# Attention scores: two full passes and a pair of half-array matmuls in place of four full passes

## The chip, the cores and the metric

The kernel runs on all 8 NeuronCores of one Trainium2 chip. Each core computes one image of the batch, with no traffic between cores. The metric is the device time in microseconds (us) of the slowest core.

## What is computed

Two attention layers follow each other on an image `x` of 512 channels and 1024 positions. Cut to what matters, a layer is:

```python
xn = group_norm(x) * w + b                        # 32 groups of 16 channels
q, k, v = Wq @ xn + bq, Wk @ xn + bk, Wv @ xn + bv   # 8 heads of 64 channels
attn = softmax((q.T @ k) * 64 ** -0.5, axis=-1)   # per head, 1024 x 1024
x = x + Wp @ (attn @ v.T).T + bp
```

## The kernel before

All work of a core is in `attention_blocks`. TensorE multiplies in `float32r`, a rounded form of float32, and precision comes from splitting: an operand is written as a high part (rounded) and a low part (what is left), and products of parts are added up in PSUM. For the projections three products are taken (high by high, high by low, low by high; `TERMS`, line 65).

A layer is worked through in 64 *row blocks* `g` (`G = HEADS * QT`): 8 heads by 8 blocks of 128 query rows. For each block TensorE forms the scores against all 1024 key positions (`scores`, line 779: two PSUM banks of 512 columns in `ps_s`, four banks in all, so that two blocks alternate). VectorE takes the row maximum (line 614), ScalarE the exponential with the row sum (line 453), VectorE the reciprocal (line 620), GpSimd scales the probabilities (line 349). Three blocks later (`LAG = 3`) TensorE transposes the probabilities in eight pieces into `ps_t` (`transpose`, line 802; matmuls at line 815), ScalarE copies the high part out (line 464), VectorE the low part (line 626). After every four blocks TensorE multiplies the transposed probabilities with the values (`probs_v`, line 819): eight full passes for the high part (line 833) and eight matmuls for the low part (line 839), which use the 128 columns of the array in two halves of 64, one for even and one for odd key tiles; ScalarE copies the result out (lines 474 and 476), and VectorE adds the two halves (line 636).

Between these, the projection of the query and key of a later head goes on in pieces of three matmuls per block (`project_qk`, line 724; matmuls at line 735), half a head (512 positions) in four blocks. In the last blocks of a layer pieces of the output projection stand there (`project_out`, line 845; matmuls at line 878). The order on each engine is written out by hand: on TensorE, each block is transposes, scores, a projection piece and, in every fourth block, the product with the values.

The query and key of half a head leave PSUM as `qk_full` (ScalarE, line 428) with the query in partitions 0 to 63 and the key in 64 to 127. ScalarE rounds the high part into `qk_part[:, 0]` (line 439), and GpSimd subtracts for the low part `qk_part[:, 1]` (line 355). Then SyncE copies both into the tiles that the scores read, by five DMAs per half head (`put_qk`, line 245): two fill `k_lh` (key low in partitions 0 to 63, key high in 64 to 127), three fill `q_parts` (variant 0 and variant 1, each with the query's two parts over the two halves of the partitions, in opposite order). Semaphores `s_kput` and `s_qput`, one for each slot (head even or odd) and half, count them, 16 for each DMA (`K_PUTS`, `Q_PUTS`, line 38). ScalarE waits for both before it overwrites `qk_part` (lines 437 and 438). TensorE waits for the keys at a head's first block and for the queries at its first and fifth block (lines 783 to 789).

The scores of a block are then four full passes, all 128 rows of the array in each, the 128 rows holding both parts of 64 channels:

```python
for w in range(2):
    for k in range(2):
        last = nc.tensor.matmul(ps_s[:, b + k, :], q_parts[:, w, s, P * qt:P * qt + P],
                                k_lh[:, s, HALF * k:HALF * k + HALF], start=w == 0, stop=w == 1)
```

Two passes with different `w` on one bank give all four products of the parts.

Of the kernel before, what the change touches and what calls it, by code (L numbers as in the profile page):

```python
# [5 lines left out]
F32 = mybir.dt.float32  # L6
F32R = mybir.dt.float32r
# [11 lines left out]
P = 128  # L19
LAYERS, B, C, T = 2, 8, 512, 1024  # L20
N = LAYERS
HEADS, CH = 8, 64
# [5 lines left out]
HALF = 512  # L28
# [6 lines left out]
RAW = 4  # L35
AHEAD = CT + 1
PIECE = 3
K_PUTS, Q_PUTS = 2 * 16, 3 * 16

# [34 lines left out]
def attention_blocks(nc, x, weights, small, consts, out):  # L76
    ctx = ExitStack()
    with ctx:
        def sb(name, shape, dt=F32):
            return ctx.enter_context(nc.sbuf_tensor(name, shape, dt))  # L80

        def sem(name):
            return ctx.enter_context(nc.semaphore(name))
# [11 lines left out]
        qk_part = sb("qk_part", [P, 2, HALF], F32R)  # L95


        q_parts = sb("q_parts", [P, 2, 2, T], F32R)
        k_lh = sb("k_lh", [P, 2, T], F32R)
        probs = sb("probs", [P, LAG, T])  # L100
        x_norm = probs
        probs_t = sb("probs_t", [P, QT, HALF], F32R)
# [23 lines left out]
        ps_s = ctx.enter_context(nc.psum_tensor("ps_s", [P, 4, HALF], F32))  # L126
# [36 lines left out]
        s_kput = [[sem(f"s_kput{s}{k}") for k in range(2)] for s in range(2)]  # L163
# [4 lines left out]
        s_score = sem("s_score")  # L168
# [18 lines left out]
        def image(t):  # L187

            return t.rearrange("(ct p) n -> p ct n", p=P)

        def out_tile(j):

            o, k = OUT_TILES[j]
            return xin[:, o, HALF * k:HALF * k + HALF]
# [32 lines left out]
        def units_done(n, i):  # L227

            return UNITS * n + AHEAD + i + 1
# [13 lines left out]
        @block.sync  # L243
        def _(sp):
            def put_qk(n, h, k):


                sp.wait_ge(s_qklow, 2 * HEADS * n + 2 * h + k + 1)
                s, cols = h % 2, slice(HALF * k, HALF * k + HALF)
                q_rows, k_rows = slice(0, CH), slice(CH, P)  # L250
                for to, of in ((k_lh[0:CH, s, cols], qk_part[k_rows, 1, :]),
                               (k_lh[CH:P, s, cols], qk_part[k_rows, 0, :])):
                    sp.dma_start(to.bitcast(F32), of.bitcast(F32)).then_inc(s_kput[s][k], 16)
                for to, of in ((q_parts[0:CH, :, s, cols], qk_part[q_rows, :, :]),
                               (q_parts[CH:P, 0, s, cols], qk_part[q_rows, 1, :]),
                               (q_parts[CH:P, 1, s, cols], qk_part[q_rows, 0, :])):
                    sp.dma_start(to.bitcast(F32), of.bitcast(F32)).then_inc(s_qput[s][k], 16)

            def load_unit(n, i, layer):

                kind, at = USES[i]
                unit = {"qk": at, "v": HEADS + at, "out": HEADS + CT + at}[kind]
                sp.dma_start(raw[:, i % RAW, :], weights[layer, unit]).then_inc(s_raw[i % RAW], 16)

            def next_unit(n, i):

                sp.wait_ge(s_wlow, units_done(n, i - RAW))
                load_unit(n, i, n if i < FIRST_NEXT else n + 1)


            for ct in range(CT):
                for k in range(2):
                    cols = slice(HALF * k, HALF * k + HALF)
                    sp.dma_start(xin[:, ct, cols], image(x)[:, ct, cols]).then_inc(s_x[ct][k], 16)
                if ct == 0:
                    sp.dma_start(cst[:, :, :], consts).then_inc(s_const, 16)
                    sp.dma_start(par[:, :, :], small).then_inc(s_par, 16)
                    load_unit(-1, FIRST_NEXT, 0)
                if ct < CT - 1:
                    load_unit(-1, FIRST_V + ct, 0)  # L280

            sp.wait_ge(s_wlow, 1)
            load_unit(-1, UNITS - 1, 0)


            for n in range(N):
                put_qk(n, 0, 0)
                for i in range(RAW):
                    next_unit(n, i)
                put_qk(n, 0, 1)  # L290
                next_unit(n, RAW)
                for i in range(2, 2 * HEADS):
                    put_qk(n, i // 2, i % 2)
                    if 4 * i - 4 in SPLIT_AT:
                        after = SPLIT_AT[4 * i - 4] + RAW
                        if n < N - 1 or after < FIRST_NEXT:
                            next_unit(n, after)

            for j, (o, k) in enumerate(OUT_TILES):

                sp.wait_ge(s_y, NP * (N - 1) + j + 1)
                sp.dma_start(image(out)[:, o, HALF * k:HALF * k + HALF], out_tile(j)).then_inc(s_out, 16)

            sp.wait_ge(s_out, 16 * NP)
# [93 lines left out]
        def _(act):  # L398
# [22 lines left out]
            for n in range(N):  # L421
# [9 lines left out]
                def qk_high(i):  # L431

                    act.wait_ge(s_qkfull, 16 * n + i + 1)
                    if i:

                        s, k, count = (i - 1) // 2 % 2, (i - 1) % 2, HEADS // 2 * n + (i - 1) // 4 + 1
                        act.wait_ge(s_kput[s][k], K_PUTS * count)
                        act.wait_ge(s_qput[s][k], Q_PUTS * count)
                    nc.scalar.activation(qk_part[:, 0, :], qk_full[:, :], ACT.Copy).then_inc(s_qkhigh, 1)  # L439

# [38 lines left out]

                qk_out(0)  # L480
                qk_high(0)
                v_high(0)
                qk_out(1)
                for t in (1, 2, 3):
                    v_high(t)
                qk_high(1)
                for t in (4, 5, 6):
                    v_high(t)
                weight_high(n, 0)
                v_high(7)  # L490
                for g in range(G + LAG):
                    qt, h = g % QT, g // QT
                    if g >= LAG:
                        probs_high(g - LAG, 0)
                        probs_high(g - LAG, 1)
                    if qk_piece(g - 1) and qk_piece(g - 1)[2] == 3 * CT:
                        qk_high(qk_piece(g - 1)[0])
                    if 1 <= g <= G and not exp_early(g - 1):
                        exp(g - 1)
                    if qk_piece(g) and qk_piece(g)[2] == 3 * CT:  # L500
                        qk_out(qk_piece(g)[0])
                    if g in COPY_AT:
                        copy_out(COPY_AT[g])
                    if exp_early(g):
                        exp(g)
                    if g in SPLIT_AT and (n < N - 1 or SPLIT_AT[g] < FIRST_NEXT):
                        weight_high(n, SPLIT_AT[g])
# [192 lines left out]
        def _(pe):  # L700
# [22 lines left out]
            for n in range(N):  # L723
# [55 lines left out]
                def scores(g):  # L779

                    h, qt, b = g // QT, g % QT, 2 * (g % 2)
                    s = h % 2
                    if qt == 0:

                        for k in range(2):
                            pe.wait_ge(s_kput[s][k], K_PUTS * (HEADS // 2 * n + h // 2 + 1))
                    if qt in (0, 4):

                        pe.wait_ge(s_qput[s][qt // 4], Q_PUTS * (HEADS // 2 * n + h // 2 + 1))
                    if g < 2:  # L790

                        pe.wait_ge(s_vlow, QT * n + 6 + 2 * g)
                    else:

                        pe.wait_ge(s_exp, G * n + g - 1)
                    for w in range(2):
                        for k in range(2):
                            last = nc.tensor.matmul(ps_s[:, b + k, :], q_parts[:, w, s, P * qt:P * qt + P],  # L798
                                                    k_lh[:, s, HALF * k:HALF * k + HALF], start=w == 0, stop=w == 1)
                    last.then_inc(s_score, 1)  # L800

                def transpose(g):

# [39 lines left out]
                early, last = 3 * (CT - 1), 3 * CT  # L843
# [79 lines left out]
                for g in range(G + LAG):  # L923
                    if g >= LAG:
                        transpose(g - LAG)
                    if g < G:
                        scores(g)
                    if g == 0:
                        project_qk(*qk_piece(-2))
                        project_qk(*qk_piece(-1))  # L930
                    if qk_piece(g):
                        project_qk(*qk_piece(g))
                    if g in OUT_PIECE_AT:
                        j, ct = OUT_PIECE_AT[g]
                        project_out(j, PIECE * ct, PIECE * ct + PIECE)
                    if g >= G:
                        project_out((4, 2, 3)[g - G], 0, early)
                    if g >= 6 and g % 4 == 2:
                        probs_v((g - 6) // 4)
# [66 lines left out]
```

## Time and profile before

| | us |
|---|---|
| median of 3 runs | 558.44 (558.11 to 559.83) |
| the profiled execution, span of its slowest core (core 3), which is also its own time | 558.4 |
| shortest span of a core in it | 554.2 |
| TensorE matmul busy, core 3 | 529.3 |
| VectorE busy | 419.8 |
| ScalarE busy | 400.9 |
| GpSimd busy | 303.5 |

A busy time is the sum of an engine's instructions on core 3. Ends of matmuls are modelled and overlap with what follows, so that starts of matmuls, not their durations, say how long one holds the array. In the profile PE is TensorE's matmuls, PEld its weight loads, DVE is VectorE, ACT is ScalarE, POOL is GpSimd, SP is SyncE and SPq the DMAs that SyncE issues. L798 is line 798 of the kernel. A shape such as `128*64` names the rows and columns of the array that a matmul uses. "issue" is time in which an engine waited for nothing that the profile shows.

### The profile page before, as it was taken

Reading aid. Unit: us, or ns where it says so; the run is one execution under the profiler, and the core shown is the slowest. Engines: PE = TensorE matmul, PEld = TensorE weight load, DVE = VectorE, ACT = ScalarE, POOL = GpSimd, SP = SyncE. Lnnn points to the kernel's source line nnn. Section 1 sums busy time; section 2 is a strip of 40 time slices with the busy share of each in tenths; the row PEclk is TensorE's granted clock in tenths of the full one; section 3 lists DMA queues with packets and bytes.
Section 4 is the critical chain, followed back from the end, with each engine's and each line's share of the span. In section 5 each row is a group of like instructions: output and inputs, shape, how many; then the busy total and the mean of one; then the engine's idle time right before and its main releaser. Section 6 shows DMA issues by size and latency. Waiting matters only on the chain.

```text
span 558.4 us, 8040 instructions; the slowest of 8 cores (554.2 to 558.4 us)
## 1 busy us (share of the span) xinstructions
PE 529.3 (95%) x2848; PEld 405.2 (73%) x2848; DVE 419.8 (75%) x665; ACT 400.9 (72%) x715; POOL 303.5 (54%) x277
## 2 busy tenths in 40 slices
PE   1999999999999999999989999999999999999997
PEld 1777777777777777677668878777777777777775
DVE  4633888888888888888393378888888888887853
ACT  3346888888888888888224588888888888888840
POOL 2623656566666666645363154656666666655521
PEclk9999999999999999999999999999999999999999
DMA  8026433233233333300000823323333222221004
GB/s 230 26 63 146 98 71 82 64 78 80 69 87 76 75 77 76 75 2 1 0 2 0 206 63 73 76 56 77 75 76 76 56 60 63 61 62 42 2 1 150
DMA packets 22088, 38.44 MB, mean 69 GB/s; under 512 B 3488, under 2 KB 3616, under 8 KB 22048
## 3 DMA queue, kind: packets, MB, share of 16 engines
q1 hardware_dynamic: 22048, 37.92, 28.0%
q8 instruction: 23, 0.38, 0.3%
q14 instruction: 17, 0.14, 0.1%
HBM read 10.65 MB, written 2.10 MB: 23 GB/s over the span
## 4 chain that ended last, share of the span: by engine, by line
PE 33%; DVE 28%; ACT 26%; issue 10%; DMA 1%; POOL 1%; SPq 0%; ACTq 0%; POOLq 0%
ACT probs_t L464 12%; DVE neg_max L614 11%; DVE head_out L636 7%; ACT probs L453 7%; DVE probs_t_low L626 6%; PE ps_t L815 5%; PE ps_s L878 5%; PE ps_s L798 5%; PE ps_s L774 4%; PE ps_s L746 4%; PE ps_qk L735 3%; ACT head_out L474 3%; ACT head_out L476 2%; PE ps_pv L833 2%; DVE row_inv L620 1%
## 5 line engine op out<-in xcount | busy, mean ns | idle before, releaser
L349 POOL TENSOR_SCALAR probs<-probs,row_inv 128x1024 f32<-128x1024 f32 x128 | 143.8, 1124 | 143.5 <-DVE row_inv L620 138.3
L453 ACT ACTIVATE probs<-ps_s,neg_max 128x1024 f32<-128x1024 f32 x128 | 144.5, 1129 | 66.7 <-DVE neg_max L614 66.4
L626 DVE TENSOR_TENSOR probs_t_low<-ps_t,probs_t 128x512 f16<-128x512 f32 x256 | 164.3, 684 | 14.3 <-ACT probs_t L464 13.5
L614 DVE TENSOR_REDUCE neg_max<-ps_s 128x1 f32<-128x1024 f32 x128 | 154.5, 1207 | 0.7 <-PE ps_s L798 0.7
L815 PEld LDWEIGHTS ps_t<-cst,probs 128*128 128x128 f32 x1024 | 111.8, 140 | 53.5 <-issue 39.6
L798 PE MATMUL ps_s<-k_lh,q_parts 128*128 128x512 f32 x512 | 149.6, 414 | 1.0 <-issue 1.0
L815 PE MATMUL ps_t<-cst,probs 128*128 128x128 f32 x1024 | 141.3, 279 | 8.2 <-DVE probs_t_low L626 7.7
L464 ACT ACTIVATE probs_t<-ps_t 128x512 fp32r<-128x512 f32 x256 | 139.5, 603 | 8.7 <-PE ps_t L815 7.5
L798 PEld LDWEIGHTS ps_s<-k_lh,q_parts 128*128 128x128 f32 x512 | 86.9, 189 | 12.8 <-issue 1.4
L735 PE MATMUL ps_qk<-xn,wqk 128*128 128x512 f32 x336 | 95.0, 393 | 0.0
L735 PEld LDWEIGHTS ps_qk<-xn,wqk 128*128 128x128 f32 x336 | 62.9, 188 | 15.2 <-ACT qk_full L428 0.8
L355 POOL TENSOR_TENSOR qk_part<-qk_full,qk_part 128x512 fp32r<-128x512 f32 x32 | 41.4, 1293 | 44.7 <-ACT qk_part L439 44.7
L620 DVE RECIPROCAL row_inv<-row_sum 128x1 f32<-128x1 f32 x128 | 20.7, 162 | 57.6 <-ACT probs L453 53.9
L833 PE MATMUL ps_pv<-probs_t,va 128*128 128x512 f32 x256 | 63.4, 390 | 0.0
L833 PEld LDWEIGHTS ps_pv<-probs_t,va 128*128 128x128 f32 x256 | 48.0, 188 | 10.6 <-issue 0.2
L636 DVE TENSOR_TENSOR head_out<-head_out 64x512 f32<-64x512 f32 x32 | 43.8, 1368 | 0.5
L371 POOL TENSOR_TENSOR va<-head_out,va 64x512 fp32r<-64x512 f32 x32 | 41.3, 1290 | 2.7
L878 PE MATMUL ps_s<-va,wvp 128*128 128x512 f32 x150 | 38.2, 401 | 1.4 <-POOL va L371 1.1
L839 PE MATMUL ps_pv<-probs_t_low,v_short 128*64 128x512 f16 x256 | 33.7, 385 | 0.0
L878 PEld LDWEIGHTS ps_s<-va,wvp 128*128 128x128 f32 x150 | 27.0, 188 | 9.0 <-POOL va L371 1.9
L428 ACT ACTIVATE qk_full<-ps_qk,qk_shift,qk_scale 128x512 f32<-128x512 f32 x30 | 23.8, 793 | 9.2 <-PE ps_qk L774 7.6
L607 DVE TENSOR_TENSOR va<-ps_s,va 128x512 fp32r<-128x512 f32 x16 | 11.1, 692 | 25.6 <-ACT va L445 25.6
(59 smaller groups left out, 423.9 us busy)
## 6 DMA issues: line engine op xcount, KB each, us to landing
raw<-weights SPq DMA_DIRECT2D x32, 256.0 KB, 2.9
k_lh<-qk_part SPq DMA_DIRECT2D x64, 128.0 KB, 2.3
q_parts<-qk_part SPq DMA_DIRECT2D x32, 256.0 KB, 3.1
q_parts<-qk_part SPq DMA_DIRECT2D x64, 128.0 KB, 3.1
xin<-x SPq DMA_DIRECT2D x8, 256.0 KB, 7.9
out<-xin SPq DMA_DIRECT2D x8, 256.0 KB, 2.5
cst<-consts SPq DMA_DIRECT2D x1, 128.0 KB, 5.0
par<-small SPq DMA_DIRECT2D x1, 28.0 KB, 4.8
```

Source lines behind the costliest of these rows:

```text
L349: nc.gpsimd.tensor_scalar(probs[:, s, :], probs[:, s, :], row_inv[:, g % 4:g % 4 + 1], PROB_SCALE, ALU.mult, ALU.mult).then_inc(s_norm, 1)
L355: nc.gpsimd.tensor_tensor(qk_part[:, 1, :], qk_full[:, :], qk_part[:, 0, :].bitcast(F32), ALU.subtract).then_inc(s_qklow, 1)
L453: nc.scalar.activation(probs[:, g % LAG, :].rearrange("p (b n) -> p b n", b=2), ps_s[:, b:b + 2, :], ACT.Exp, bias=neg_max[:, g % 4:g % 4 ...
L464: nc.scalar.activation(probs_t[:, 4 * b:4 * b + 4, q:q + P], ps_t[:, b, :].rearrange("p (k q) -> p k q", k=4), ACT.Copy).then_inc(s_phigh, 1)
L614: nc.vector.reduce_max(neg_max[:, g % 4:g % 4 + 1], ps_s[:, b:b + 2, :], AX.XY, negate=True).then_inc(s_max, 1)
L626: nc.vector.tensor_tensor(probs_t_low[:, 4 * b:4 * b + 4, q:q + P], ps_t[:, b, :].rearrange("p (k q) -> p k q", k=4), probs_t[:, 4 * b:4 * ...
L636: nc.vector.tensor_tensor(head_out[r, 0, :], head_out[0:CH, 0, :], head_out[0:CH, 1, :], ALU.add).then_inc(s_osum, 1)
L735: last = nc.tensor.matmul(ps_qk[:, :], wqk[:, h % 2, w, P * (j % CT):P * (j % CT) + P], xn[:, v, j % CT, HALF * k:HALF * k + HALF], start= ...
L798: last = nc.tensor.matmul(ps_s[:, b + k, :], q_parts[:, w, s, P * qt:P * qt + P], k_lh[:, s, HALF * k:HALF * k + HALF], start=w == 0, stop ...
L815: last = nc.tensor.transpose(ps_t[:, b, P * k:P * k + P], probs[:, g % LAG, P * c:P * c + P], ident)
L833: nc.tensor.matmul(ps_pv[:, :], v_view[:, h, kt, :], probs_t[:, kt, :], start=kt == 0, stop=False)
L878: mm = nc.tensor.matmul(bank, wvp[:, o, w, P * ct:P * ct + P], a_view[:, ct, v, HALF * k:HALF * k + HALF], start=i in firsts, stop=i in lasts)
```

## The change

The first of the two products becomes, as before, one full pass for each bank, now query high (in both halves of the partitions) by key high and key low. In place of the second pair of full passes there are two matmuls of 64 rows each, query low by key high: one in array rows 0 to 63 for the first bank, one in rows 64 to 127 for the second. For the second one the key's high part of the second half of the positions must also lie in partitions 64 to 127; the new tile `k_copy` holds it, filled by one DMA more with the second half of a head. `k_lh` becomes `k_hl`, with the high part in partitions 0 to 63 and the low part in 64 to 127. `q_parts` holds high and low in the same order in both halves, so that two DMAs fill it instead of three. The product of the two low parts isn't formed any more.

```diff
-K_PUTS, Q_PUTS = 2 * 16, 3 * 16
+K_PUTS, Q_PUTS = (2 * 16, 3 * 16), 2 * 16
...
-        k_lh = sb("k_lh", [P, 2, T], F32R)
+        k_hl = sb("k_hl", [P, 2, T], F32R)
+        k_copy = sb("k_copy", [P, 2, HALF], F32R)
...
-                for to, of in ((k_lh[0:CH, s, cols], qk_part[k_rows, 1, :]),
-                               (k_lh[CH:P, s, cols], qk_part[k_rows, 0, :])):
+                for to, of in ((k_hl[0:CH, s, cols], qk_part[k_rows, 0, :]),
+                               (k_hl[CH:P, s, cols], qk_part[k_rows, 1, :])):
                     sp.dma_start(to.bitcast(F32), of.bitcast(F32)).then_inc(s_kput[s][k], 16)
+                if k:
+                    sp.dma_start(k_copy[CH:P, s, :].bitcast(F32),
+                                 qk_part[k_rows, 0, :].bitcast(F32)).then_inc(s_kput[s][k], 16)
                 for to, of in ((q_parts[0:CH, :, s, cols], qk_part[q_rows, :, :]),
-                               (q_parts[CH:P, 0, s, cols], qk_part[q_rows, 1, :]),
-                               (q_parts[CH:P, 1, s, cols], qk_part[q_rows, 0, :])):
+                               (q_parts[CH:P, :, s, cols], qk_part[q_rows, :, :])):
                     sp.dma_start(to.bitcast(F32), of.bitcast(F32)).then_inc(s_qput[s][k], 16)
...
-                        act.wait_ge(s_kput[s][k], K_PUTS * count)
+                        act.wait_ge(s_kput[s][k], K_PUTS[k] * count)
...
-                            pe.wait_ge(s_kput[s][k], K_PUTS * (HEADS // 2 * n + h // 2 + 1))
+                            pe.wait_ge(s_kput[s][k], K_PUTS[k] * (HEADS // 2 * n + h // 2 + 1))
...
-                    for w in range(2):
-                        for k in range(2):
-                            last = nc.tensor.matmul(ps_s[:, b + k, :], q_parts[:, w, s, P * qt:P * qt + P],
-                                                    k_lh[:, s, HALF * k:HALF * k + HALF], start=w == 0, stop=w == 1)
-                    last.then_inc(s_score, 1)
+                    rows = slice(P * qt, P * qt + P)
+                    for k in range(2):
+                        nc.tensor.matmul(ps_s[:, b + k, :], q_parts[:, 0, s, rows], k_hl[:, s, HALF * k:HALF * k + HALF],
+                                         start=True, stop=False)
+
+                    nc.tensor.matmul(ps_s[:, b, :], q_parts[0:CH, 1, s, rows], k_hl[0:CH, s, 0:HALF], start=False,
+                                     stop=True)
+                    nc.tensor.matmul(ps_s[:, b + 1, :], q_parts[CH:P, 1, s, rows], k_copy[CH:P, s, :], start=False,
+                                     stop=True).then_inc(s_score, 1)
```

## Rows read from the trace of the kernel before

**Rows 1.** Cores: core, us from first to last instruction, clock.

```profile
core 3: 558.4 us, clock 0.997
```

**Rows 2.** The page: busy us and share by engine; chain that ended last, by engine.

```profile
PE 529.3 (95%) x2848; PEld 405.2 (73%) x2848; DVE 419.8 (75%) x665; ACT 400.9 (72%) x715; POOL 303.5 (54%) x277
...
PE 33%; DVE 28%; ACT 26%; issue 10%; DMA 1%; POOL 1%; SPq 0%; ACTq 0%; POOLq 0%
```

**Rows 3.** Same chain, start of layer 0, in order of time: start us, us, what.

```profile
48.66 1.17 PE ps_s L798 x4
72.32 0.92 PE ps_s L798 x4
```

**Rows 4.** Same chain, end of layer 0.

```profile
236.31 0.93 PE ps_s L798 x4
249.08 0.93 PE ps_s L798 x4
```

**Rows 5.** Same chain, a steady stretch of layer 0.

```profile
156.57 0.86 ACT probs_t L464 x2
161.18 1.54 DVE head_out L636
```

**Rows 6.** Stretches of four row blocks: length, busy us of PE, PEld, DVE, ACT, POOL.

```profile
65.84:78.78 12.94, 12.94 (x77) 10.33 (x76) 10.14 (x17) 11.05 (x22) 5.80 (x5) 1.00 0.30 70
81.60:95.25 13.65, 13.52 (x78) 10.18 (x76) 11.64 (x18) 11.48 (x21) 9.00 (x9) 1.00 0.32 78
```

**Rows 7.** Timeline, steady stretch: start us, us, engine, line, operation, count.

```profile
153.81 1.18 PE L798 MATMUL ps_s<-k_lh,q_parts 128*128 128x512 f32 x4
156.16 1.21 DVE L614 TENSOR_REDUCE neg_max<-ps_s 128x1 f32<-128x1024 f32 x1
```

**Rows 8.** Timeline, scores from their second matmul, and the query-key piece behind.

```profile
159.34 0.86 PE L798 MATMUL ps_s<-k_lh,q_parts 128*128 128x512 f32 x3
160.04 0.39 PE L735 MATMUL ps_qk<-xn,wqk 128*128 128x512 f32 x1
```

**Rows 9.** Timeline, TensorE from full array to column halves and back.

```profile
162.33 0.39 PE L833 MATMUL ps_pv<-probs_t,va 128*128 128x512 f32 x1
162.65 0.11 PEld L839 LDWEIGHTS ps_pv<-probs_t_low,v_short 128*64 128x64 bf16 x2 [0.35 <-issue]
...
163.32 0.38 PE L839 MATMUL ps_pv<-probs_t_low,v_short 128*64 128x512 f16 x2
163.63 0.14 PEld L815 LDWEIGHTS ps_t<-cst,probs 128*128 128x128 f32 x1 [0.41 <-issue]
```

**Rows 10.** Timeline, first full-array float32r load and matmuls behind column halves.

```profile
272.19 0.30 PEld L878 LDWEIGHTS ps_s<-va,wvp 128*128 128x128 f32 x2 [0.41 <-issue]
...
272.53 0.19 PEld L878 LDWEIGHTS ps_s<-va,wvp 128*128 128x128 f32 x1
```

**Rows 11.** Who waited for whom: us in total, times, longest us.

```profile
DVE neg_max L614 <- PE ps_s L798: 0.7, 2, 0.4
ACT probs_t L464 <- PE ps_t L815: 7.5, 16, 1.9
ACT qk_part L439 <- DMA q_parts<-qk_part: 3.9, 2, 2.0
```

**Rows 12.** Timeline, output projection of layer 0: ScalarE's waits for transposes.

```profile
264.06 1.09 ACT L464 ACTIVATE probs_t<-ps_t 128x512 fp32r<-128x512 f32 x2 [0.55 <-PE ps_t L815]
267.01 1.09 ACT L464 ACTIVATE probs_t<-ps_t 128x512 fp32r<-128x512 f32 x2 [1.86 <-PE ps_t L815]
```

**Rows 13.** The page: DMA issues, KB each, median us to landing.

```profile
k_lh<-qk_part SPq DMA_DIRECT2D x64, 128.0 KB, 2.3
```

**Rows 14.** Timeline, SyncE's queue before head 1, and head 1's first scores.

```profile
67.32 1.09 SPq L253 DMA_DIRECT2D k_lh<-qk_part  x2
68.45 2.03 SPq L257 DMA_DIRECT2D q_parts<-qk_part  x3
...
72.08 1.17 PE L798 MATMUL ps_s<-k_lh,q_parts 128*128 128x512 f32 x4
```

## The prediction

> **What bounds the kernel now.** I read the cores first: core 3 is the slowest and its span is 558.4 us at a granted clock of 0.997 [rows 1], so the clock is no term of the sum. That span is 0.04 us under the median of the runs shown, 558.44, so the sum is made against 558.4 and carries over as it is. Then busy times and chain [rows 2]: TensorE shows 95% busy, yet only 33% of the chain is TensorE's; VectorE and ScalarE have 28% and 26%. The average is made of two kinds of stretches, and a row block (128 query rows of a head) is worth something different in each.
>
> At the start of a layer the chain runs through TensorE, scores included: nine score blocks from 48.66 to 72.32 [rows 3], and five more at the layer's end, 236.31 to 249.08 [rows 4]. Layer 1 repeats this with nine and five, so 28 of the 128 blocks lie on the path. In between the chain goes from ScalarE's copies of transposes to VectorE's sums and back, and TensorE isn't on it [rows 5]. The lengths say how near it is: four blocks that TensorE alone paces, busy without a gap, take 12.94 us, and the steady four take 13.65 [rows 6]. So TensorE has 13.65 - 12.94 = 0.71 us to spare in four steady blocks; 28 blocks have nothing to spare.
>
> **The change part by part.** *The scores on TensorE.* Four full passes become two full ones and two of 64 rows, of which the diff wants both at once. From the start of the second full pass (159.34) to the first matmul of the next piece (160.04) there are three passes in 0.70 us now, 0.23 each [rows 8]. Passes over part of the array's rows occur nowhere in the trace. The nearest row is line 839, which uses the array's columns in halves: two weight loads start together, and three pairs take 163.32 - 162.65 = 0.67, so a pair costs 0.22, about one pass [rows 9]. But the change of shape costs something both ways. The first half-array load starts 0.32 after the last full matmul (162.33 to 162.65), where a pass takes 0.23; the first full load behind starts 0.31 after the last pair (163.32 to 163.63) [rows 9]. And the load that comes then is not hidden: behind line 839 the first float32r matmul of line 878 holds the array for 272.53 - 272.19 = 0.34, which is 0.11 more than 0.23 [rows 10].
>
> So the new stretch is 0.32 to the pair's loads, 0.11 for a load of 128 float32r columns, 0.31 from the pair to the next full load, 0.11 for that load: 0.85 where 0.70 stood, **0.15 us more** in each block. The saved pass (0.23) is smaller than two changes of shape (0.38). The ends: line 839's own first load hides all but 0.02, which would make it 0.76, or +0.06; if the second half's load queues behind the first's, 0.96, or +0.26. I take 0.15, because float32r with 128 columns is what both loads are.
>
> The rows of line 839 don't say whether shape or number type causes the wait, as both change there. The Trainium skill, TensorEngine Tiling (Array Packing), section Key Properties, says that changing the tiling mode drains the engine. By that rule the shape is the cause, and the sum is the 563.8 below; were the type the cause, it would be the 554.3 of the first rival.
>
> *What the 0.15 is worth.* On the 28 blocks it is paid in full: 28 x 0.15 = 4.2 us. In the other 100, 25 fours, 4 x 0.15 = 0.60 fits into 0.71 and leaves 0.11. Because the spare time stands at some transposes and not at all, I charge between nothing and that 0.11, half of it: 25 x 0.05 = 1.2 us. What is late next there is the transposes, which ScalarE then waits for; the scores themselves are not late. They are complete 0.32 + 0.11 + 0.22 = 0.65 after the second pass starts, against 0.47 + 0.22 = 0.69 now, and VectorE takes them later anyway: scores of 153.81 to 154.99 are read at 156.16 [rows 7], and all waits of the maxima for scores are 0.7 us [rows 11].
>
> *The puts on SyncE.* The first half of a head goes from five issues to four, the second stays at five, with one moved from q to k: 160 issues become 144. A q issue takes 2.03/3 = 0.68 us, a k issue 1.09/2 = 0.55 [rows 14]. The extra k copy lands one issue later. Before head 1 the second k issue starts at about 67.87 and lands 2.3 later [rows 13], at 70.2; the scores that need it start at 72.08 [rows 14]. So 1.9 us of cover becomes 1.3: nothing. Without this cover each head would pay up to 0.6 us. At a layer's start there is none, but there ScalarE's split of the second half waits some 2 us for q (3.9 in two waits) [rows 11]: it comes 0.68 sooner, the extra k issue gives 0.55 back, and I put the two at zero, with 0.7 us either way. Behind SyncE's waits stand only puts and weight loads. ScalarE's wait for the puts has another count and still ends with q, which now comes no later; what is queued behind it, the exponentials, isn't delayed. VectorE and GpSimd issue what they did.
>
> *The product of low parts.* It leaves the result's work and no instruction besides the passes counted above.
>
> **Sum:** 558.4 + 4.2 + 1.2 = **563.8 us**. With the ends: +0.06 gives 28 x 0.06 = 1.7 and 560.1; +0.26 gives 28 x 0.26 = 7.3 and, past the spare time, 25 x (1.04 - 0.71) = 8.2, together 574.
>
> **The rivals.** *The shape costs nothing (faster).* If row halves keep their loads hidden, where column halves of another type did not, the pair takes one slot: 0.47 for 0.70, -0.23 a block. The place is again the 28 blocks: at most 28 x 0.23 = 6.4 us, 552.0. But ScalarE stands close behind. The first three blocks of each layer have no transposes and gain in full: 6 x 0.23 = 1.4. For the other 22 the gain is at most what ScalarE waited for transposes, 7.5 us in all [rows 11], less twice (0.55 + 1.86) in the output projection [rows 12]: 2.7. So 558.4 - 4.1 = **554.3 us**. The steady blocks give nothing, their chain is elsewhere. It decides the sign as soon as the two changes of shape together cost under 0.23. For it: loads and matmuls of line 839 do run two at a time. Against it: the 0.32 and 0.31 of rows 9. The Trainium skill, TensorE: Matmul & The Clock Gate, Part 3, has matmuls in different row strips start some 4 ns apart, with loads that overlap matmuls of other strips; by that rule, with no charge for the change of shape, the time is this 554.3. The trace agrees on the two-at-a-time, by column halves alone.
>
> *Only the loads are hidden.* The shape's waits stay, 0.32 + 0.31 = 0.63: -0.07 a block, at most 2 us on the 28, so some 557.4 us.
>
> *The change doesn't do what it says.* If the two matmuls run one after the other, 0.22 more: 0.85 + 0.22 = 1.07, +0.37. Then 28 x 0.37 = 10.4, and TensorE paces the rest: 25 x (1.48 - 0.71) = 19.2; **588 us**. Against it: the two outputs are in different banks and the two operands in different partitions, and line 839's pairs don't do it.
>
> **How the numbers follow.** Chances: the forecast with its ends 0.57, no cost 0.20, loads hidden 0.11, one after the other 0.12. A measurement of this kernel can tell 0.3%, 1.7 us (556.8 to 560.1). Of the forecast's 0.57, 0.06 is at its low end, inside that bound; of the third case 0.09 is inside and 0.02 faster; of the no-cost case 0.01 inside. Slower: 0.51 + 0.12 = 0.63; same: 0.06 + 0.09 + 0.01 = 0.16; faster: 0.19 + 0.02 = 0.21. The likeliest case has its own range of 560 to 574. The range that should hold 8 in 10 reaches down to 554, for the no-cost case, and up to 574; out of it stay the serial case and a little of the no-cost case below 554.
>
> **What would show it.** If right: the load of the pair's first matmul some 0.3 us behind the second full pass, both halves starting together, then 0.3 to the next load, and 0.85 in place of 0.70; four blocks at the start of a layer (65.84 to 78.78 now) take about 13.5 instead of 12.94, and the steady four 13.65 to 13.75; TensorE's share of the chain rises. The step on steady blocks is wrong if they grow by more than 0.11 with 0.15 a block. The k step is wrong if a head's first scores wait for SyncE's copies. The whole is wrong if the pair's loads start within 0.25 of the pass before, as they do in a run of full passes, or if the two halves start 0.2 apart.

## The result, and the profile after

The change makes the kernel slower: 563.87 us in the median of 4 runs against 558.28 for before (ratio 1.0101, 95% interval 1.0081 to 1.0121). A second measurement beside others gave 564.18 against 558.78 (1.0104, 1.0084 to 1.0124). Here and below, a median is over all runs, while a ratio leaves out the executions in which the cores of a die ran at a lower granted clock and took longer. The forecast was 563.8. The sum hits the time closer than its terms deserve; the section on the prediction says which of them did not hold.

From the page of the changed kernel and its list of cores:

```profile
PE 539.7 (96%) x2848; PEld 375.2 (67%) x2848; DVE 420.6 (75%) x665; ACT 401.5 (72%) x715; POOL 302.9 (54%) x277
...
PE 65%; DVE 15%; ACT 12%; issue 5%; DMA 1%; POOL 1%; SPq 0%; POOLq 0%; ACTq 0%
...
core 5: 561.1 us, clock 0.997
```

These answer to [rows 1, 2]. TensorE has 2848 matmuls as before and is busy 10 us longer; its share of the chain goes from 33% to 65%. The other engines' work is what it was.

The timeline of the changed kernel around one pair; L801 are the full passes, L804 and L806 the pair, L738 the next piece:

```profile
157.25 0.39 PE L801 MATMUL ps_s<-k_hl,q_parts 128*128 128x512 f32 x1
157.57 0.18 PEld L804 LDWEIGHTS ps_s<-k_hl,q_parts 64*128 64x128 f32 x1 [0.35 <-issue]
157.57 0.49 PE L804 MATMUL ps_s<-k_hl,q_parts 64*128 64x512 f32 x1
157.57 0.18 PEld L806 LDWEIGHTS ps_s<-k_copy,q_parts 64*128 64x128 f32 x1
157.57 0.50 PE L806 MATMUL ps_s<-k_copy,q_parts 64*128 64x512 f32 x1
...
158.00 0.19 PEld L738 LDWEIGHTS ps_qk<-xn,wqk 128*128 128x128 f32 x1 [0.25 <-issue]
...
158.34 0.19 PEld L738 LDWEIGHTS ps_qk<-xn,wqk 128*128 128x128 f32 x1
```

Read it as [rows 8 to 10]. The pair's loads start 0.32 after the second full pass (157.25 to 157.57), both at once, and so do the two matmuls. The next full load comes 0.43 later, which is a load of 0.11 that nothing hides, the pass, and 0.10 for the change back. Then the first full matmul holds the array 0.34 instead of 0.23, so another load of 0.11 is in the open. Together 0.32 + 0.43 + 0.11 = 0.86 us where 0.70 stood.

The four blocks at the start of layer 0 and the next four, as in [rows 6] (length, then busy us of PE, PEld, DVE, ACT, POOL):

```profile
65.85:79.51 13.66, 13.66 (x77) 9.29 (x77) 10.26 (x17) 11.18 (x21) 5.77 (x6) 1.00 0.30 67
79.51:93.16 13.65, 13.65 (x78) 9.29 (x77) 11.63 (x18) 11.52 (x22) 8.94 (x9) 1.00 0.34 78
```

The first four went from 12.94 to 13.66, the steady four stayed at 13.65, and TensorE has no gap in either. That is most of the picture: the dearer block is paid where TensorE paces, and in the steady blocks it uses up the spare time nearly to the last hundredth. TensorE's waits for VectorE before its transposes (in total, times, longest), before and then after, show the same:

```profile
PE ps_t L815 <- DVE probs_t_low L626: 7.7, 24, 1.0
```

```profile
PE ps_t L822 <- DVE probs_t_low L629: 1.4, 4, 0.5
```

In steps, as the median over the eight cores' traces (starts of the products with the values as marks), before and after: from a layer's first scores to its first product 17.18 to 17.97 us and 17.07 to 17.92; the first four blocks after it 12.94 to 13.66 in both layers; the twelve fours that follow 163.55 to 163.65 and 163.49 to 163.66; the last two fours 27.03 to 27.15 and 27.02 to 27.14. So 3.1 us are the two starts, 0.3 the steady blocks, 0.2 the ends.

### The profile page after: what moved, and what is told of

The parts are those of the page before. It is cut to its first block, busy times and chain, and to the rows that moved or that the text cites. A ratio compares the mean times of both kernels' runs of the same rounds, so it can differ in the third digit from the quotient of the medians.

```text
span 561.1 us, 8024 instructions; the slowest of 8 cores (558.8 to 561.1 us)
## 1 busy us (share of the span) xinstructions
PE 539.7 (96%) x2848; PEld 375.2 (67%) x2848; DVE 420.6 (75%) x665; ACT 401.5 (72%) x715; POOL 302.9 (54%) x277
## 4 chain that ended last, share of the span: by engine, by line
PE 65%; DVE 15%; ACT 12%; issue 5%; DMA 1%; POOL 1%; SPq 0%; POOLq 0%; ACTq 0%
PE ps_t L822 14%; PE ps_qk L738 12%; PE ps_s L801 7%; PE ps_pv L840 6%; PE ps_s L804 6%; ACT probs_t L467 6%; DVE neg_max L617 5%; PE ps_s L885 5%; PE ps_s L777 4%; PE ps_s L749 4%; DVE head_out L639 4%; PE ps_pv L846 3%; ACT probs L456 3%; DVE probs_t_low L629 3%; PE ps_qk L885 1%
## 5 line engine op out<-in xcount | busy, mean ns | idle before, releaser
L822 PE MATMUL ps_t<-cst,probs 128*128 128x128 f32 x1024 | 136.4, 275 | 1.4 <-DVE probs_t_low L629 1.4
L822 PEld LDWEIGHTS ps_t<-cst,probs 128*128 128x128 f32 x1024 | 115.5, 140 | 32.0 <-issue 17.3
L738 PE MATMUL ps_qk<-xn,wqk 128*128 128x512 f32 x336 | 107.2, 429 | 0.0
L801 PE MATMUL ps_s<-k_hl,q_parts 128*128 128x512 f32 x256 | 90.3, 433 | 0.3 <-issue 0.3
L738 PEld LDWEIGHTS ps_qk<-xn,wqk 128*128 128x128 f32 x336 | 54.6, 188 | 31.8 <-issue 25.9
L840 PE MATMUL ps_pv<-probs_t,va 128*128 128x512 f32 x256 | 64.7, 395 | 0.0
L806 PE MATMUL ps_s<-k_copy,q_parts 64*128 64x512 f32 x128 | 63.6, 497 | 0.0
L804 PE MATMUL ps_s<-k_hl,q_parts 64*128 64x512 f32 x128 | 63.6, 497 | 0.0
L840 PEld LDWEIGHTS ps_pv<-probs_t,va 128*128 128x128 f32 x256 | 47.6, 188 | 12.0 <-issue 1.5
L804 PEld LDWEIGHTS ps_s<-k_hl,q_parts 64*128 64x128 f32 x128 | 23.4, 183 | 46.2 <-issue 46.2
L801 PEld LDWEIGHTS ps_s<-k_hl,q_parts 128*128 128x128 f32 x256 | 39.0, 191 | 1.5 <-issue 0.7
```

What stands on the lines that cost most here:

```text
L738: last = nc.tensor.matmul(ps_qk[:, :], wqk[:, h % 2, w, P * (j % CT):P * (j % CT) + P], xn[:, v, j % CT, HALF * k:HALF * k + HALF], start= ...
L801: nc.tensor.matmul(ps_s[:, b + k, :], q_parts[:, 0, s, rows], k_hl[:, s, HALF * k:HALF * k + HALF], start=True, stop=False)
L804: nc.tensor.matmul(ps_s[:, b, :], q_parts[0:CH, 1, s, rows], k_hl[0:CH, s, 0:HALF], start=False, stop=True)
L822: last = nc.tensor.transpose(ps_t[:, b, P * k:P * k + P], probs[:, g % LAG, P * c:P * c + P], ident)
L840: nc.tensor.matmul(ps_pv[:, :], v_view[:, h, kt, :], probs_t[:, kt, :], start=kt == 0, stop=False)
```

## The experiments

Theory: the two changes of array shape and the loads they leave in the open cost 0.38 us, more than the pass saved, and this is paid at the starts of the layers. Rivals: the puts carry part of it; the halves don't overlap; the type, not the shape, causes the wait; every block pays.

**Four full passes, all else as changed.**

```diff
-                    for k in range(2):
-                        nc.tensor.matmul(ps_s[:, b + k, :], q_parts[:, 0, s, rows], k_hl[:, s, HALF * k:HALF * k + HALF],
-                                         start=True, stop=False)
-
-                    nc.tensor.matmul(ps_s[:, b, :], q_parts[0:CH, 1, s, rows], k_hl[0:CH, s, 0:HALF], start=False,
-                                     stop=True)
-                    nc.tensor.matmul(ps_s[:, b + 1, :], q_parts[CH:P, 1, s, rows], k_copy[CH:P, s, :], start=False,
-                                     stop=True).then_inc(s_score, 1)
+                    for w in range(2):
+                        for k in range(2):
+                            last = nc.tensor.matmul(ps_s[:, b + k, :], q_parts[:, w, s, rows],
+                                                    k_hl[:, s, HALF * k:HALF * k + HALF], start=w == 0, stop=w == 1)
+                    last.then_inc(s_score, 1)
```

> Undoes the matmul part alone: four full passes again, with the changed layout, the changed puts and the k copy kept. Theory (the changes of array shape are the cost): 0.70 us from the second full pass to the next piece, 12.94 us for the first four TensorE-paced blocks, time of before, 558.3 us within 1.5. Rival (the other order of the puts and the extra k copy carry part of it): the first scores of a layer or of a head start later and the time stays 1 to 3 us above 558.3.

560.29 us against 558.95 on the same chip, 1.0026 (1.0015 to 1.0037). All stage lengths from the first scores on are those of before (17.18, 12.95, 163.59, 27.05), so the pair and its changes of shape carry the stages. But 1.3 us stay, which the theory didn't have; the rival has the size, and the two kernels without the copy, further down, look for its place.

**No pair at all.** The product of query low and key high is left out.

```diff
-                        nc.tensor.matmul(ps_s[:, b + k, :], q_parts[:, 0, s, rows], k_hl[:, s, HALF * k:HALF * k + HALF],
-                                         start=True, stop=False)
-
-                    nc.tensor.matmul(ps_s[:, b, :], q_parts[0:CH, 1, s, rows], k_hl[0:CH, s, 0:HALF], start=False,
-                                     stop=True)
-                    nc.tensor.matmul(ps_s[:, b + 1, :], q_parts[CH:P, 1, s, rows], k_copy[CH:P, s, :], start=False,
-                                     stop=True).then_inc(s_score, 1)
+                        last = nc.tensor.matmul(ps_s[:, b + k, :], q_parts[:, 0, s, rows],
+                                                k_hl[:, s, HALF * k:HALF * k + HALF], start=True, stop=True)
+                    last.then_inc(s_score, 1)
```

> Leaves out the pair of half-array matmuls, and with it the product of query low and key high; two full passes remain in each block. Theory: TensorE saves 0.47 us a block against before, but only the first three blocks of each layer gain in full (6 x 0.47 = 2.8 us), the rest at most 2.7 us more, so 552.8 to 555.5 us, with the steady four blocks still at 13.6 us. Rival (TensorE bounds the steady blocks too): 4 x 0.47 = 1.9 us less in each four, 12 to 13.6 us there, and some 515 to 540 us in all.

557.92 us against 558.95, 0.9983 (0.9968 to 0.9999): half of the score matmuls, with the k copy still filled, are worth 1 us. The three stretches of this kernel's trace are the four at the start and two steady fours:

```profile
64.20:76.94 12.74, 11.95 (x69) 8.58 (x68) 10.04 (x17) 11.13 (x22) 5.78 (x5) 1.00 0.37 90
76.94:90.53 13.59, 11.94 (x69) 8.54 (x68) 11.57 (x18) 11.47 (x22) 8.95 (x8) 1.00 0.29 64
145.25:158.88 13.63, 11.94 (x70) 8.57 (x68) 11.61 (x18) 11.52 (x23) 8.94 (x8) 1.00 0.35 87
```

TensorE is busy 11.94 of 13.63 us in the steady four, and the length doesn't move: the rival is out. Even the start gains only 0.2 in its four, because VectorE and ScalarE are right behind: the chain of that four runs through VectorE's maxima and ScalarE's copies and exponentials, and TensorE isn't on it. The gain is below the 2.8 to 5.5 us that were expected: the copies' 1.3 us are still in it, and the last two fours of each layer take 27.5 us instead of 27.0, for a reason that stays open.

**Both 64-row matmuls in one half of the array.**

```diff
-                    nc.tensor.matmul(ps_s[:, b, :], q_parts[0:CH, 1, s, rows], k_hl[0:CH, s, 0:HALF], start=False,
-                                     stop=True)
-                    nc.tensor.matmul(ps_s[:, b + 1, :], q_parts[CH:P, 1, s, rows], k_copy[CH:P, s, :], start=False,
-                                     stop=True).then_inc(s_score, 1)
+                    for k in range(2):
+                        last = nc.tensor.matmul(ps_s[:, b + k, :], q_parts[0:CH, 1, s, rows],
+                                                k_hl[0:CH, s, HALF * k:HALF * k + HALF], start=False, stop=True)
+                    last.then_inc(s_score, 1)
```

> Puts both 64-row matmuls into array rows 0 to 63, one behind the other; the number of changes of shape stays, the results are the same. Theory (in the change the two run at the same time): 0.22 us more a block, 0.86 + 0.22 = 1.08 us from the second full pass to the next piece; TensorE then paces all blocks, the four take 13.66 + 0.9 = 14.5 us, and the time is some 585 to 592 us. Rival (the halves do not overlap in the change either): 563.9 us, as the change.

588.03 us in a single run. A start and a steady four of this kernel:

```profile
66.44:80.98 14.54, 14.54 (x78) 9.72 (x76) 10.41 (x17) 11.18 (x21) 5.78 (x6) 1.00 0.28 63
139.14:153.68 14.54, 14.54 (x78) 9.72 (x76) 11.82 (x18) 11.73 (x22) 8.95 (x9) 1.00 0.31 73
```

14.54 is 0.88 over the change's 13.66, 0.22 a block: in the change the halves do run together. Now that TensorE has nothing to spare, steady fours pay as much as the first.

**The pair split, so that the shape changes twice as often.**

```diff
-                    for k in range(2):
-                        nc.tensor.matmul(ps_s[:, b + k, :], q_parts[:, 0, s, rows], k_hl[:, s, HALF * k:HALF * k + HALF],
-                                         start=True, stop=False)
-
+                    nc.tensor.matmul(ps_s[:, b, :], q_parts[:, 0, s, rows], k_hl[:, s, 0:HALF], start=True, stop=False)
                     nc.tensor.matmul(ps_s[:, b, :], q_parts[0:CH, 1, s, rows], k_hl[0:CH, s, 0:HALF], start=False,
                                      stop=True)
+                    nc.tensor.matmul(ps_s[:, b + 1, :], q_parts[:, 0, s, rows], k_hl[:, s, HALF:T], start=True, stop=False)
                     nc.tensor.matmul(ps_s[:, b + 1, :], q_parts[CH:P, 1, s, rows], k_copy[CH:P, s, :], start=False,
                                      stop=True).then_inc(s_score, 1)
```

> Doubles the changes of shape: full pass, half, full pass, half, on the same operands with the same results. Theory (each change of shape costs 0.09 and an exposed load of 0.11): two further changes and no overlap, about 0.61 us more a block than the change, the four at some 16.1 us, and 630 to 645 us in all. Rival (only the missing overlap costs, the changes of shape are free): as with both matmuls in one half, 585 to 592 us.

636.97 us in a single run. Its timeline shows every change by itself, half (L801), full (L803), half (L804), and full again (L738):

```profile
153.54 0.18 PEld L801 LDWEIGHTS ps_s<-k_hl,q_parts 64*128 64x128 f32 x1 [0.24 <-issue]
...
153.97 0.19 PEld L803 LDWEIGHTS ps_s<-k_hl,q_parts 128*128 128x128 f32 x1 [0.24 <-issue]
...
154.40 0.18 PEld L804 LDWEIGHTS ps_s<-k_copy,q_parts 64*128 64x128 f32 x1 [0.24 <-issue]
...
154.83 0.19 PEld L738 LDWEIGHTS ps_qk<-xn,wqk 128*128 128x128 f32 x1 [0.25 <-issue]
```

0.43 us from load to load where 0.23 is usual here: each change costs 0.20, in either direction, its load in the open included. The start four is 16.07 long, as expected.

**The number type changes, the shape doesn't.** In the changed kernel the low probabilities are multiplied with all 128 columns, half of them another key tile's values, so the attention output differs.

```diff
-                        r = slice(CH * (kt % 2), CH * (kt % 2) + CH)
-                        last = nc.tensor.matmul(ps_pv[r, :], v_short[:, h, kt, :], probs_t_low[:, kt, :], start=False,
-                                                stop=kt >= QT - 2)
+                        last = nc.tensor.matmul(ps_pv[:, :], v_short[:, h, kt // 2 * 2:kt // 2 * 2 + 2, :].rearrange("p a c -> p (a c)"), probs_t_low[:, kt, :],
+                                                start=False, stop=kt == QT - 1)
```

> In the change, the product of the low probabilities uses all 128 columns (64 of them on another key tile's values, so the attention output isn't the reference's): float16 and bfloat16 as before, no change of array shape there. Theory (the shape causes the wait): the first of these matmuls starts 0.23 us after the last float32r one, in place of 0.32, with its load hidden. Rival (the number type causes it): 0.32 us remains.

The timeline from the last float32r matmul (L840) to the first of bfloat16 weights (L845):

```profile
153.11 0.39 PE L840 MATMUL ps_pv<-probs_t,va 128*128 128x512 f32 x1
153.33 0.10 PEld L845 LDWEIGHTS ps_pv<-probs_t_low,v_short 128*128 128x128 bf16 x1 [0.26 <-issue]
153.34 0.39 PE L845 MATMUL ps_pv<-probs_t_low,v_short 128*128 128x512 f16 x1
```

0.23 where line 839 had 0.32 [rows 9]: the wait is the shape's. (Eight full passes where four pairs stood make this kernel slow, 579.91 us; that is not the question here.)

**The pair only where VectorE and ScalarE pace, and only where TensorE does.** Elsewhere the four full passes.

```diff
+                    if 12 <= g < 54:
...
+                    else:
+                        for k in range(2):
+                            last = nc.tensor.matmul(ps_s[:, b + k, :], q_parts[:, 1, s, rows],
+                                                    k_hl[:, s, HALF * k:HALF * k + HALF], start=False, stop=True)
+                    last.then_inc(s_score, 1)
```

The pair stands under the condition, which is `g < 12` in the second kernel.

> The pair only in blocks 12 to 53 of a layer, four full passes in the others, changed layout and puts everywhere. Theory (the dearer block is paid only where TensorE paces): the start of a layer is back at 17.1 and 12.94 us, the steady four stay at 13.65 us in spite of 42 pairs a layer, and the time is that of four full passes everywhere, 558.5 to 560.5 us. Rival (every pair costs the same): 42 of 64 blocks keep two thirds of the change's 5 us, 562 us or more.

> The reverse: the pair only in blocks 0 to 11 of a layer. Theory: the whole rise at the start of both layers, 0.8 us up to the first product with the values and 0.73 us in the four after it, 3.1 us in two layers over four full passes everywhere, some 562 to 563.5 us. Rival (every pair costs the same): 12 of 64 blocks, about 1 us over four full passes, 560 to 561.3 us.

With the pair in 42 steady blocks of each layer: 561.20 us against 558.86 (1.0039, 1.0027 to 1.0051). With it in the first 12: 562.79 against the same (1.0069, 1.0056 to 1.0082). Start and one steady four of the first kernel, then of the second:

```profile
67.48:80.41 12.93, 12.93 (x77) 10.33 (x76) 10.14 (x17) 11.05 (x22) 5.79 (x5) 1.00 0.34 76
121.71:135.49 13.78, 13.78 (x78) 9.20 (x77) 11.69 (x18) 11.51 (x22) 9.02 (x9) 1.00 0.36 87
```

```profile
67.11:80.79 13.68, 13.68 (x77) 9.30 (x76) 10.22 (x17) 11.18 (x21) 5.79 (x6) 1.00 0.31 68
121.47:135.24 13.77, 13.47 (x78) 10.17 (x76) 11.67 (x18) 11.48 (x23) 9.00 (x8) 1.00 0.37 89
```

The same steady four lasts 13.78 with pairs and 13.77 without. Over four full passes everywhere (1.0026) the 84 steady pairs add 0.13%, some 0.7 us, and the 24 start pairs 0.43%, some 2.4 us; by the intervals each of these differences is uncertain by some 0.9 us. The first time is above the theory's range by 0.7 us, but the change's rise is not spread evenly over its pairs: 84 steady ones add less than 24 at the start. The traces put less into the steady stretches than 0.7: the one four where the pairs begin takes 13.88 instead of 13.6 in each layer, but later ones give part of it back (12.91 for 13.07, 13.66 for 13.74), and the twelve fours together grow by 0.15 in a layer, 0.3 in all. The second kernel shows the reverse, which the theory didn't have: the four in which its pairs end takes 13.34 instead of 13.6, so that some 0.25 of each start's rise is paid back there. Why the place where the pairs begin or end moves 0.25 us stays open; it means that the shares of starts and steady blocks are exact to about that much a layer.

**Four full passes without the k copy, and with its tile but no copy.**

```diff
-                if k:
-                    sp.dma_start(k_copy[CH:P, s, :].bitcast(F32),
-                                 qk_part[k_rows, 0, :].bitcast(F32)).then_inc(s_kput[s][k], 16)
```

The matmuls are those of the four full passes above, and the count of the key's DMAs goes back to two. The first kernel drops the tile `k_copy` too; the second keeps it.

> Four full passes with the changed layout, without the k copy: four DMAs for each half of a head where before had five. Theory (the copy is hidden): the same as four full passes with the copy, within 0.5 us, and the same stage lengths. Rival (the copy and its place ahead of q are what leaves the four full passes 1.3 us above before): at or below the time of before.

> Four full passes, changed layout, the tile k_copy laid out in memory but never filled or read (16 DMAs fewer than with the copy). Theory (what leaves four full passes with the copy about 1.2 us above those without it is the copy's DMAs): as without the copy, the time of before within 0.6 us, 1.8 us between the longest span and the time. Rival (the place of the tiles in memory does it): as with the copy, 1 to 1.5 us above before, 2.1 us between span and time.

559.17 us against 558.86 (1.0003, 0.9994 to 1.0011) and 558.55 against 558.78 (0.9996, 0.9987 to 1.0006). With the copies it was 1.0026. So sixteen DMAs of 128 KB cost 1.3 to 1.7 us, and the theory that they are hidden falls; the tile's place in memory shows no cost.

Part of it is at the first scores of layer 0, as the rival of the first experiment had it. In the changed kernel's trace the copy is issued at 44.92 and lands 2.7 later, at 47.6 (the last line, from the view of the tile `k_copy`); the first scores start 0.1 behind:

```profile
44.92 0.58 SPq L256 DMA_DIRECT2D k_copy<-qk_part  x1
...
47.72 0.70 PE L801 MATMUL ps_s<-k_hl,q_parts 128*128 128x512 f32 x2 [0.27 <-issue]
```

```profile
DMA to landing us min/median/max: 2.7/2.7/2.7
```

On all eight cores of both profiles of the changed kernel, and of the four full passes with the copy, the first scores start 0.1 us behind the copy's landing, which comes 0.6 to 0.7 (median) after that of the key put before it. So TensorE waits for the copy there, though the profile names no releaser (`issue`). It idles 2.0 us on the slowest core of the change's second profile, where the copy takes 4.5 to land. Over the eight cores the longest of these waits is 0.8 to 1.0 us in the one profile of each of the three kernels without the copy (before included), and 1.1 to 2.2 in the nine profiles with it; the medians, 0.1 to 0.3 and 0.0 to 0.5, overlap. The slowest core makes the time. Another 0.3 to 0.4 lies outside the spans: between the longest span and the time of a run there are 1.8 us in the three kernels without the copy and 2.0 to 2.2, on average, in the eight with it. What happens there the profiles don't show, so it stays open.

**The change once more.**

> The changed kernel once more, beside the one above and before on one chip. Theory: 3 us at the two layer starts, under 0.4 us in the steady blocks of each layer, about 1 us for the copy, so 4.5 to 5.5 us over before, of which the cores' mean span shows 4. Rival (the changed kernel differs between chips or calls): outside 4 to 6 us over before.

5.4 us over before. Over all measurements of both, the cores' mean span is 4.3 us longer (555.6 to 559.9), the longest of the eight stands 2.4 instead of 1.4 above the mean, and 0.35 lies outside the spans. The 4.3 hold the 3.6 of the stages.

No version here that keeps the product of query low and key high beats before: four full passes without the copy can't be told from it.

## Why the prediction was right or wrong

*The price of the block held.* 0.85 us was forecast from the column halves of line 839, 0.86 was measured, with the pieces as named: 0.32, a load of 0.11, the change back, a load of 0.11. Both ends that were kept open are out: no load was hidden, and the second half's load does not queue. With the type held fixed, each change of shape costs 0.20 us in the split run; with the type alone changed there is no wait. The Trainium skill, TensorEngine Tiling (Array Packing), section Key Properties, says that changing the tiling mode drains the engine. The traces agree with it. Both matmuls of the pair start at 157.57, and one in the place of two saves 0.22. The Trainium skill, TensorE: Matmul & The Clock Gate, Part 3, has matmuls in different row strips start some 4 ns apart and run together; the trace agrees with that too, to the 0.01 us that it shows. It is the uncounted changes of shape that make the first rival's 554.3 wrong, and with no load hidden the second rival's 557.4.

*The 28 blocks did not all pay.* The step that failed is "on the 28 blocks it is paid in full". The two starts paid 3.1 us where 2.7 were charged, but not on 18 blocks: the stretches that grew hold 22 score blocks, eleven a layer. The four behind the first product paid 0.18 each (0.72 in 12.94), somewhat above the 0.15, the seven before it 0.11 to 0.12. The ten at the ends, three of each five in the four just before the last two fours, paid some 0.2 instead of 1.5. They are on the chain, but the chain's pieces there held waits. Two transposes around that stretch, before and then after:

```profile
235.14 1.17 PE L815 MATMUL ps_t<-cst,probs 128*128 128x128 f32 x8 [0.98 <-DVE probs_t_low L626]
...
260.36 1.16 PE L815 MATMUL ps_t<-cst,probs 128*128 128x128 f32 x8 [0.53 <-DVE probs_t_low L626]
```

```profile
235.69 1.05 PE L822 MATMUL ps_t<-cst,probs 128*128 128x128 f32 x7 [0.52 <-DVE probs_t_low L629]
...
261.16 1.16 PE L822 MATMUL ps_t<-cst,probs 128*128 128x128 f32 x8 [0.17 <-DVE probs_t_low L629]
```

TensorE's waits for VectorE shrink from 0.98 to 0.52 and from 0.53 to 0.17: that is where the dearer blocks went. The brackets in the rows of before were the sign that slack stood around these blocks.

*The steady blocks* were charged 1.2 us and paid 0.3. That four blocks have 0.71 to spare was right, and enough; the pairs used nearly exactly that.

*The k copy* was put at zero and costs 1.3 to 1.7 us with what comes of it in the slowest core. The step "it comes 0.68 sooner" failed: from layer 0's first put to the second half's k put it is 7.8 us after and 7.9 before (medians of the cores), and ScalarE's two waits for q sum to 4.0 us, where before had 3.9 [rows 11]. One q issue fewer moved no fewer bytes. On the page of the changed kernel the DMAs of 256 KB for q land after 3.5 us, where before had 3.1, and those for k after 2.3 as before [rows 13]:

```profile
q_parts<-qk_part SPq DMA_DIRECT2D x64, 256.0 KB, 3.5
...
k_hl<-qk_part SPq DMA_DIRECT2D x64, 128.0 KB, 2.3
...
k_copy<-qk_part SPq DMA_DIRECT2D x16, 128.0 KB, 2.3
```

The page of before:

```profile
q_parts<-qk_part SPq DMA_DIRECT2D x32, 256.0 KB, 3.1
q_parts<-qk_part SPq DMA_DIRECT2D x64, 128.0 KB, 3.1
```

So nothing pays back the later keys at the kernel's first scores, and the prediction's own sign for a wrong k step came true there: they wait for SyncE's copy. For the other heads the cover held: on all cores of both profiles of the change, the copy lands 0.9 us or more before a head's first scores, except at layer 1's first head, where it comes down to 0.1 and TensorE idles 0.2 at most.

*The sum* was 5.4 and the rise is 5.4 to 5.6, by luck: 1.3 and 0.9 too much at the ends and in the steady blocks stand against 0.4 too little at the starts and the copy's 1.3 to 1.7. These pieces make 4.9 to 5.3, so up to 0.7 us has no place. Part of it may be the clock: in the ten executions of the change that list their cores the slowest core is always one whose mean granted clock is at most 0.998, in before in 32 of 48; no run tests this. The base was luck too. 558.4 is the span of an execution and can't be its time too, as the table of before has it: in all 48 executions of before that list both, the time lies 1.7 to 1.8 us above the longest span. It met the median because that profile's longest span is above the usual 557.0. The serial rival (588) is the kernel with both matmuls in one half, 588.03, and not the change.

## To carry to other kernels

Price a change of array shape like an instruction: here 0.20 us each way, nearly a full pass of 512 columns (0.23), so one pair between full passes costs more than it saves; several in a row, as the four of line 839, spread the two changes over more. Before a term is paid "in full" on the chain, look at whether its neighbours there last longer than their plain length, which is slack, and how near the next chain is. A copy that is hidden behind a head's work in the middle can still be the last thing to land at the start, where nothing covers it. An engine at 95% can be made 1.6 us lighter in every 13.6 (13.52 to 11.94 busy, with no pair) and gain nothing there, when two others hand work back and forth.

## What the hardware showed that I had not expected

Kernels with sixteen more DMAs of 128 KB have 0.3 to 0.4 us more between the longest core's span and the time of a run (1.8 against 2.0 to 2.2), for a reason that stays open. And the granted clock fell on single cores between the layers. Before, on core 3, the two stretches around it read:

```profile
285.00:290.00 5.00, 3.62 (x16) 2.69 (x16) 4.90 (x16) 2.61 (x4) 4.22 (x5) 1.00 0.00 2
290.00:295.00 5.00, 4.88 (x16) 3.97 (x17) 3.04 (x9) 1.23 (x1) 1.75 (x3) 0.69 0.02 3
```

The clock's mean is 0.69 in the second, so part of it ran at the lower of the two levels, after TensorE had been busy 3.62 of 5 us. On cores 3 and 7 of before, and on 0 and 5 of the changed kernel's profile, the way from the last product with the values to the next layer's scores took 49.3 us, on the others 47.7 to 48.0. It is 1.6 us in the slowest core of both profiles and so no part of the difference of these two spans.
